# Two 3x3 convolutions and an 8x8 block fit on eight cores: the fit's chunks set closer together, the completion of held outputs spread over more steps

### What does this kernel compute?

```python
# x: (16, 16, 512, 512) f32, w1, w2: (16, 16, 3, 3)
out = relu(conv3x3(x, w1) + b1)
y = conv3x3(out, w2) + b2 + x

# second layer, on y
left = y shifted right by one column, zero in column 0
d = y - left
In_max = abs(d).max()                     # over the whole tensor
x1 = round(d / lsb) * lsb                 # lsb: a power of two from In_max
# image 0 alone, in blocks of 8x8: each of its 16 channels is fitted by
# channel 0, channel 1 and a constant (3x3 normal equations, inverse)
r1 = quantised fit
rr = where(squared error of the block <= 10, r1, x1 of the block)
rr = where(channels 0 and 1 are flat in the block, x1 of the block, rr)
return rr[None] + left                    # rr (16, 512, 512) is added to all 16 images
```

### What was edited?

The arguments of the main program's schedule change. A stage of the fit now takes 4 steps instead of 6, a chunk begins each 48 steps instead of each 72 (steps 50, 98, 146, 194 instead of 50, 122, 194, 266). The held outputs are completed from step 246 on, one each 14 steps, instead of from step 340 on, one each 7. The last begins at step 456 instead of 445; the sweep ends at step 481. Nothing else is changed.

```diff
         base = 2 * EXACT + LAG + 6
-        self.fit = Schedule(base, base + BASE_LEAD + 3 * 72 + 66 + 8, HELD, stretch=6, spacing=72, apart=7)
+        self.fit = Schedule(base, base + BASE_LEAD + 3 * 48 + 44 + 8, HELD, stretch=4, spacing=48, apart=14)
```

### Where does the old version spend its time?

How to read it: one execution, slowest core, us unless ns; L and a number is a source line. 1 busy time by engine, 2 the same in 40 slices (tenths; PEclk the granted TensorE clock), 3 DMA queues, 4 the chain that set the end, 5 groups by cost and what they waited for, 6 DMA issues and landing times.

```text
span 1811.9 us, 78585 instructions; the slowest of 8 cores (1793.4 to 1811.9 us)
## 1 busy us (share of the span) xinstructions
PE 1691.1 (93%) x35788; PEld 730.9 (40%) x35788; DVE 1565.1 (86%) x1001; ACT 1321.7 (73%) x1364; POOL 1362.9 (75%) x882
## 2 busy tenths in 40 slices
PE   7988999999999999999999989899999899898895
PEld 3543344433344344434444333334334444444442
DVE  5885999979896989889887988888988789998995
ACT  5554888887888788888888767777778755665562
POOL 1323989988899989988998877778878357586586
PEclk8999999999999999999999999999999999999998
DMA  6795887669666957687758989989995458786774
GB/s 201 215 254 91 130 120 106 87 98 156 99 100 102 152 86 107 101 143 113 106 88 126 160 159 182 174 161 165 168 197 83 141 182 271 250 271 237 239 248 142
DMA packets 185631, 281.34 MB, mean 155 GB/s; under 512 B 15408, under 2 KB 146640, under 8 KB 185296
## 3 DMA queue, kind: packets, MB, share of 16 engines
q0 software_dynamic: 122496, 121.65, 47.3%
q1 hardware_dynamic: 62528, 154.61, 27.3%
q10 hardware_dynamic: 272, 0.00, 0.0%
HBM read 349.47 MB, written 48.39 MB: 220 GB/s over the span
## 4 chain that ended last, share of the span: by engine, by line
PE 73%; issue 7%; DMA 4%; POOL 4%; DVE 4%; ACT 4%; SPq 3%; POOLq 0%; ACTq 0%; DVEq 0%
PE P L1089 73%; DMA d_scratch<-early_a 3%; SPq L806 3%; POOL early_a L916 2%; POOL ot_a L927 2%; DVE xl_a L1321 1%; ACT y_a L1042 1%; DVE hl_a L1331 1%; ACT hh_a L1036 1%; DMA bsum_a<-in_brows 1%; ACT hh_a L1032 1%; DVE most_e_a L1326 1%; DVE maxes_a L1350 1%; DVE yt_a L1345 0%; DMA xy_a<-in_own 0%
## 5 line engine op out<-in xcount | busy, mean ns | idle before, releaser
L1089 PE MATMUL P<-x_a,w_a 64*32 64x512 f16 (+1 forms) x14736 | 1225.6, 381 | 27.8 <-issue 25.0
L1089 PE MATMUL P<-hh_a,w_a 64*64 64x512 f16 (+1 forms) x10944 | 1138.3, 382 | 20.9 <-issue 10.3
L950 POOL TENSOR_TENSOR early_a<-y_a 128x1024 f16<-128x1024 f16 x456 | 862.0, 1901 | 190.5 <-ACT y_a L1042 146.8
L1042 ACT ACTIVATE y_a<-P,bias_a 128x1024 f16<-128x1024 f32 x456 | 510.0, 1119 | 249.2 <-PE P L1089 241.3
L1089 PEld LDWEIGHTS P<-hh_a,w_a 64*64 64x64 f16 (+1 forms) x10944 | 412.0, 98 | 679.0 <-issue 237.0
L1364 DVE TENSOR_REDUCE most_d_a<-early_a 128x1 f32<-128x2048 f16 x228 | 520.0, 2281 | 91.7 <-POOL early_a L950 90.9
L1356 DVE TENSOR_REDUCE most_x_a<-x_a 128x1 f32<-128x2048 f16 x232 | 527.9, 2276 | 0.0
L1089 PEld LDWEIGHTS P<-x_a,w_a 64*32 64x32 f16 (+1 forms) x14736 | 471.0, 96 | 96.2 <-issue 43.2
L1036 ACT ACTIVATE hh_a<-P,bias_a 128x1024 f16<-128x1024 f32 x400 | 442.8, 1107 | 7.2 <-PE P L1089 7.2
L916 POOL TENSOR_TENSOR early_a<-yt_a 128x1024 f32<-128x1024 f32 x64 | 123.0, 1923 | 236.6 <-DVE yt_a L1345 124.6
L1089 PE MATMUL P<-hh_a,wh_a 64*32 64x512 f16 (+1 forms) x1656 | 255.3, 385 | 17.5 <-ACT P L999 11.1
(11 more groups left out here) (108 smaller groups left out, 1176.8 us busy)
## 6 DMA issues: line engine op xcount, KB each, us to landing
x_a<-in_x POOLq DMA_DIRECT2D x232, 512.0 KB, 6.4
xt_a<-in_x SPq DMA_DIRECT2D x72, 512.0 KB, 6.9
xy_a<-in_own SPq DMA_DIRECT2D x64, 512.0 KB, 7.3
out<-ot_a SPq DMA_DIRECT2D x48, 512.0 KB, 5.1
rt_a<-rr_scratch SPq DMA_DIRECT2D x24, 512.0 KB, 5.6
y_scratch<-yt_a SPq DMA_DIRECT2D x16, 512.0 KB, 8.1
ot_a<-y_scratch SPq DMA_DIRECT2D x32, 256.0 KB, 7.1
rt_a<-rr_scratch SPq DMA_DIRECT2D x32, 256.0 KB, 8.7
```

What stands on the lines that cost most here:

```text
L950: nc.gpsimd.tensor_tensor(out=d16[:, u.m % DC, :, :], in0=y[:, :, 1:W + 1], in1=y[:, :, 0:W], op=ALU.subtract).then_inc(bd_done, 1)
L1042: nc.scalar.activation(y16[:, u.m % YC, :, 1:W + 1], bank(P2, u.s), ACT.Identity, bias=bias2[:, 0:1]).then_inc(by_done, 1)
L1089: mm = nc.tensor.matmul(P[to, :], kernel[rows, :], src[rows, :], start=first, stop=last, skip_group_check=True)
```

### How long did it take before?

| | before |
|---|---|
| three runs | 1816.56 us median (1812.68 to 1836.59) |
| profiled execution | 1813.72 us, span 1811.9 us on core 3, the others 1793.4 to 1800.0 us |
| TensorE busy | 1691.1 us, 93% |
| VectorE busy | 1565.1 us, 86% |
| ScalarE busy | 1321.7 us, 73% |
| GpSimd busy | 1362.9 us, 75% |
| DMA | 281.34 MB, mean 155 GB/s |
| chain that ended last | TensorE 73%, issue 7%, DMA, GpSimd, VectorE and ScalarE 4% each |

### What happened to the run time?

The kernel now needs 2.2% more time.

The change makes the kernel slower: 1857.12 us median of 6 runs (before, beside them, 1820.29 us), ratio 1.0215 with a 95% interval of 1.0183 to 1.0248. The loss is clear; whether it is over 2% isn't. The forecast was 1806 us. The medians are of all runs, but each ratio leaves out the runs in which the cores of a die showed a lower granted clock and took longer.

The account below looks back on a forecast made before the run. TensorE was taken to set the sweep's pace. 1816.6 us, less 19 for spread completions, plus 10 for the fit on VectorE, made about 1807 us; the forecast was 1806 us, between 1786 and 1826 us.

Parts of the forecast that it names:

- TensorE sets the pace of the sweep where nothing is to wait for: In the sweep's clean rows TensorE was taken as the limit, busy 99.94 of 100 us and 50.00 of 50 us.
- VectorE will be about 96% busy, so a chunk costs 2 to 3 us, 10 us in all: In the sweep beside the fit: VectorE about 96% busy for 190 steps, costing 2 to 3 us per chunk, 10 us.
- The way to the other side that the prediction named: Between chunks VectorE and GpSimd can't catch up, y buffers fill, TensorE loses 8 us or more per chunk: about 1830 us.
- Completions crowd the DMA engines, 23 us; spread over twice the steps, 17 to 20 us come back: While held outputs are completed: DMA crowding costs about 23 us; halving their extra share wins 17 to 20 us.
- The end of the sweep and the exact stage don't change: The sweep's end and the exact stage behind it were to stay as before, adding nothing to the sum.

### Why was the prediction wrong?

**The main cause: too little time between the stages of a chunk.** The fit of image 0 runs in four chunks beside the sweep. The change set two things of the fit, the distance of the chunks (72 to 48 steps) and that of the stages inside a chunk (6 to 4 steps). With the stages alone 4 steps apart the kernel took 1856.73 us, 1.0226 times the time before; with the chunks alone 48 steps apart it took 1816.44 us, 1.0000 times. With the whole change but the stages behind the coefficients kept 6 steps apart, the ratio was 1.0013 (0.9978 to 1.0047). ScalarE, VectorE and GpSimd hand a chunk to each other, and each takes its instructions in order. ScalarE's scaling was due one step (2.6 us) after its own last squares, while VectorE needs 5.3 us in between for the sum and the choice (3.3 us in the kernel before). ScalarE stood for 3 to 4.5 us per chunk on the slowest core, 14.0 us in four, with the sweep's work queued behind it, and TensorE's wait for ScalarE rose from 0.7 to 26.7 us at 240 to 800 us. With the scaling and the stores behind it 4 steps later, all else as in the change, the ratio fell from 1.0215 to 1.0123.

The rest, a little over half, is in the stages before it: GpSimd has its terms, their sum and the difference within eight steps instead of twelve. In each chunk it waited 2.4 us for VectorE's rounding and fell behind the sweep, so that ScalarE found no room for y; ScalarE waited 20.7 us for that. That it is in the stages behind the coefficients is shown by the run that spaced just those. The chain of waits inside it is read from the trace. Whether the early hand-over or the work packed into fewer steps carries it wasn't separated.

The two engines also lengthen each other's work. VectorE's 22 instructions of a chunk took 13.9 us before, 20.5 us in the changed kernel, 14.3 us with the chunks alone closer, 20.9 us with the stages alone closer, and 15.0 us with the later stages 6 steps apart (means over chunks and cores, worked out from the traces). How much of the loss this carries, and how much of it only follows from GpSimd's backlog, wasn't separated either.

**A part of the price is TensorE's clock.** The four chunks' steps, 50 to 242, took 41.7 us more (554.2 against 512.5 us). In the same steps TensorE stood idle 36.1 us instead of 8.6, and its matmuls ran at the lower clock long enough to lose 14.3 us instead of 0.2 (means of the cores, worked out from the traces): 27.5 and 14.1 us. Windows of the changed kernel at the first of chunk 0's waits, where ScalarE lacked room for y (busy us and count of TensorE, weight loads, VectorE, ScalarE and GpSimd; then TensorE's granted clock, DMA share, GB/s):

```profile
330.00:334.00 4.00, 4.00 (x98) 1.65 (x92) 3.96 (x4) 1.34 (x2) 3.00 (x2) 1.00 0.77 126
334.00:338.00 4.00, 0.94 (x22) 0.33 (x16) 2.34 (x2) 2.70 (x4) 3.98 (x4) 1.00 0.00 0
338.00:342.00 4.00, 4.00 (x60) 1.55 (x56) 3.56 (x2) 2.29 (x4) 4.00 (x3) 0.57 0.91 135
342.00:348.00 6.00, 6.00 (x136) 2.50 (x124) 1.19 (x1) 5.62 (x8) 5.96 (x5) 1.00 0.69 93
```

TensorE was busy 0.94 of 4 us, and in the next 4 us its granted clock was 0.57, most of them at the lower level of 1.2 GHz: 60 matmuls instead of 98. Over 240 to 800 us the mean was 0.97 instead of 1.00 on the slowest core.

**Step by step:**

- *TensorE sets the pace of the sweep where nothing is to wait for.* Right; the quietest stretches take 2.61 us per step before (62.7 us for 24 steps) and 2.65 us after (63.6 us).
- *VectorE will be about 96% busy, so a chunk costs 2 to 3 us, 10 us in all.* This is the step that failed. It priced the fit by VectorE's busy share. Chunks 48 steps apart cost nothing; stages 4 steps apart cost 8 to 11.5 us per chunk, 42 us in all, and the forecast had no term for the time between stages. VectorE was busy 511.69 of 560 us at 240 to 800 us, 91%. The share had been added up from a row at 500 to 600 us taken as the sweep alone (84.36 us), which holds about 10 us of a chunk's work. The way to the other side that the prediction named, 8 us or more per chunk, had about the size and not the reason: it blamed too little time between chunks for VectorE and GpSimd to catch up.
- *Completions crowd the DMA engines, 23 us; spread over twice the steps, 17 to 20 us come back.* The price of today was about right: in the kernel before, 25.7 us of TensorE's time stand in pauses (over 0.9 us from one matmul's start to the next one's) in steps 242 to 464, mean of the cores. The gain failed, and this is the second step that did. The DMA share fell to 0.82 and x landed earlier, yet steps 242 to 464 took 610.0 instead of 611.4 us, and the pauses were 24.9 us. The price was taken as a matter of the average load, and it goes by the number of completions: with the fit changed alone steps 340 to 464, with almost all of the 16 completions, took 350.8 us; with 7 of them moved ahead of step 340 they took 340.6 us, and steps 242 to 340 rose from 258.3 to 269.8 us. That is about 1.5 us per completion in either place.
- *The end of the sweep and the exact stage don't change.* Nearly so: from step 464 to the end the kernel took 425.4 us before and 427.2 us after, medians of the cores.

**What a completion's 1.5 us is made of** is narrowed but not settled. These are TensorE's pauses over 0.9 us in steps 242 to 464, from the traces' records of matmuls and of the instruction queue (blocks of 16 KB), eight cores together. "Paced loads" is the changed kernel with each of a completion's loads held back to a later step:

```
                    pauses   that end 1.35 to 1.75 us after the landing of a block
before                133      114
after                 130      110
paced loads           117       95
```

The page's queue table before has 285 packets on the instruction queue in 1812 us, one in 6.4 us on average; pauses that had nothing to do with them would fall into so narrow a place behind one about once in 16. That points to TensorE waiting there for its next instructions, about as often as there are completions (16 per core). The pauses go with the completions and not with the blocks: before, 21 of the 133 stand in steps 242 to 340, where almost nothing is completed, though 43 of the stretch's 98 blocks per core land there; after, 65 of the 130. Loads close behind the stores aren't the reason, as the kernel with paced loads took 1863.63 us, ratio 1.0211, as the change itself. What in a completion would delay a block wasn't tried, and no run moved the blocks themselves. The Trainium skill, "Runtime: NRT & Kernel Launch", section "Instruction fetch mechanics", says that each engine's instructions come in 16 KiB blocks over a DMA queue of its own and that crossing a block's border is "mostly hidden". The 16 KB blocks agree with the trace. If these pauses are such borders, some in this kernel are not hidden and cost 1 to 3 us.

### What carries over to other kernels?

When work is laid beside a pipeline in stages at fixed steps, check the distance between stages against the time of the longest chain between two engines, piece by piece and with the backlog the other engine may have, before looking at busy shares. Here that chain took 3.3 us with slack and 5.3 us with the engines behind, against one step of 2.6 us. An in-order engine that waits 3 us for a side task delays everything queued behind it. Change the distance of stages and the density of tasks in separate runs; here one cost 2% and the other nothing. And before spreading transfers to unload the DMA engines, find out whether their price goes by load or by count.

### What did the runs show of the hardware that wasn't expected?

**Small VectorE operations wait for GpSimd's.** VectorE's coefficients of chunk 0 in the changed kernel, in order of time, and GpSimd beside them:

```profile
294.67 3.62 DVE L459 SCALAR_TENSOR_TENSOR st_a<-st_a 128x32 f32<-128x32 f32 x1
...
300.06 1.82 DVE L456 TENSOR_TENSOR st_a<-st_a 128x16 f32<-128x16 f32 x1
301.91 1.88 DVE L456 TENSOR_TENSOR st_a<-bs_a,st_a 128x16 f32<-128x16 f32 x1
```

```profile
294.46 3.77 POOL L950 TENSOR_TENSOR early_a<-y_a 128x1024 f16<-128x1024 f16 x2
...
299.89 1.95 POOL L409 TENSOR_TENSOR xt_a<-xt_a,st_a 128x1024 f32<-128x1024 bf16 x1 [0.92 <-DVE st_a L568]
301.80 1.95 POOL L411 TENSOR_TENSOR xt_a<-xt_a,st_a 128x1024 f32<-128x1024 bf16 x1
```

An operation on 32 elements per partition, 0.19 us in the kernel before, took 3.62 us and ended at 298.29 us, as GpSimd's pair ended at 298.23: it got no turn between the two. The last two shown ended at 301.88 and 303.79, as GpSimd's did at 301.84 and 303.75. The Trainium skill, "SBUF — State Buffer", section "Who interferes with whom", says that a VectorE instruction with two SBUF inputs contends with a GpSimd instruction that reads SBUF, over a port pair that is an exclusive lock, and that issue order decides who blocks. The trace agrees for these. It makes VectorE's part of a chunk depend on where GpSimd stands, so a stage needs more room than the sum of its operations' own times.

The distance of stages decides what meets. The last two operations shown met GpSimd's terms, which start as soon as the coefficients are there. Where the terms came two steps later (the kernel whose later stages were 6 steps apart), the 13 coefficient instructions took 5.9 us per chunk, against 10.8 us in the changed kernel and 6.3 us before (means of chunks and cores).

**The clock fell after a pause of some 3 us.** TensorE waited 3.06 us from 334.4 us on, and in the 4 us from 338 us its granted clock was 0.57 and it did 60 matmuls instead of 98. So a wait of TensorE can cost more than its own length: over the four chunks' steps 27.5 us of added idle time came with 14.1 us lost to the lower clock.
